# Summing the relation layer's edge tiles in pairs in TensorE's accumulator, on one NeuronCore

### What is the reference?

```python
def _L3_gnn_ref(node_repr, weight, bias, edge_index, edge_types):
    h_all = jnp.einsum('ni,roi->rno', node_repr, weight)
    src, dst = (edge_index[0], edge_index[1])
    msgs = h_all[edge_types, src]
    messages = jax.ops.segment_sum(msgs, dst, num_segments=node_repr.shape[0])
    return messages + bias
...
x = x + _L3_gnn_ref(_layernorm(x, axis=-1), L3_gnn_weight, L3_gnn_bias, edge_index, edge_type_8)
```

### What does the change do?

The number of tiles per block is rounded up to an even number, so that both tiles of a pair belong to the same block: ST goes from 416 to 440, and with it the gathers, the one-hot matrices and the matmuls. The second matmul of a pair accumulates onto the first in the same part of the PSUM bank. VectorE adds once per pair: 220 adds instead of 416, and it reads the block's place once per pair, four pairs at a time. The map has one entry per pair. In the sort, block sizes are rounded to 256 slots.

```diff
--- before.py
+++ after.py
@@ -33,7 +33,7 @@
 ET = -(-(EC + 1) // U) * U
 R = 16
 RING = 32
-ST = -(-((E + T * 127) // 128) // R) * R
+ST = -(-((E + T * 255) // 256) // 2) * 4
 G = 5
 EPS = 1e-5
 WT = 8
@@ -1210,7 +1210,7 @@
 
 
     QUAD, BANKS, AHEAD = 4, 8, 20
-    assert ST % RING == 0
+    assert ST % QUAD == 0
     with ExitStack() as ctx:
         sb, ps, sem = bufs(nc, ctx, tag)
         idx = sb("idx", [128, ST], I32)
@@ -1219,7 +1219,8 @@
         pp = ps("pp", [128, BANKS, 512])
         staged, hot_ready, multiplied, added = sem("staged"), sem("hot_ready"), sem("multiplied"), sem("added")
         gathered = g.moved
-        before = [g.count(j, 16 * (ST // RING)) - 16 * (ST // RING) for j in range(RING)]
+        turns = [16 * len(range(j, ST, RING)) for j in range(RING)]
+        before = [g.count(j, turns[j]) - turns[j] for j in range(RING)]
         block = ctx.enter_context(stage(nc, g))
 
         @block.sync
@@ -1248,10 +1249,10 @@
                 j = n % RING
                 pe.wait_ge(gathered[j], 16 * (n // RING + 1) + before[j])
                 pe.wait_ge(hot_ready, n // QUAD + 1)
-                half = slice(n % 2 * width, (n % 2 + 1) * width)
                 if n % 2 == 0 and n >= 2 * BANKS:
                     pe.wait_ge(added, n // 2 - BANKS + 1)
-                last = nc.tensor.matmul(pp[0:P, n // 2 % BANKS, half], hot[:, j, :], got[:, j, :], start=True, stop=True)
+                last = nc.tensor.matmul(pp[0:P, n // 2 % BANKS, 0:width], hot[:, j, :], got[:, j, :],
+                                        start=(n % 2 == 0), stop=(n % 2 == 1))
                 if n % 2 == 1:
                     last.then_inc(multiplied, 1)
 
@@ -1265,21 +1266,20 @@
         def _(dve):
             for n in range(0, AHEAD, QUAD):
                 one_hots(n)
-            for n in range(ST):
-                if n % QUAD == 0:
-                    keys = load_keys(nc, mybir.EngineType.DVE, g.kmap, n, QUAD, T)
-                    if n + AHEAD < ST:
-                        done = n + AHEAD + QUAD - RING
-                        if done > 0:
-                            dve.wait_ge(multiplied, done // 2)
-                        one_hots(n + AHEAD)
-                dve.drain()
-                half = slice(n % 2 * width, (n % 2 + 1) * width)
-                dve.wait_ge(multiplied, n // 2 + 1)
-                part = row(acc, keys[n % QUAD], 0, width)
-                last = nc.vector.tensor_tensor(part, part, pp[0:P, n // 2 % BANKS, half], ALU.add)
-                if n % 2 == 1:
-                    last.then_inc(added, 1)
+            for n in range(0, ST, 2):
+                pair = n // 2
+                if pair % QUAD == 0:
+                    several = min(QUAD, ST // 2 - pair)
+                    keys = load_keys(nc, mybir.EngineType.DVE, g.kmap, pair, several, T)
+                if n % QUAD == 0 and n + AHEAD < ST:
+                    done = n + AHEAD + QUAD - RING
+                    if done > 0:
+                        dve.wait_ge(multiplied, done // 2)
+                    one_hots(n + AHEAD)
+                dve.drain()
+                dve.wait_ge(multiplied, pair + 1)
+                part = row(acc, keys[pair % QUAD], 0, width)
+                nc.vector.tensor_tensor(part, part, pp[0:P, pair % BANKS, 0:width], ALU.add).then_inc(added, 1)
 
 
 def store(nc, g, tag, dram, src, width, done=None, value=16):
@@ -1995,7 +1995,7 @@
         self.key, self.pos, self.pad, self.tmp, self.hot, self.run, self.one = (
             sb(m, [128, ET]) for m in ("key", "pos", "pad", "tmp", "hot", "run", "one"))
         self.each = sb("each", [128, 5, ET], BF16)
-        self.tiles, self.padrow = sb("tiles", [1, ST]), sb("padrow", [128, 1])
+        self.tiles, self.padrow = sb("tiles", [1, ST // 2]), sb("padrow", [128, 1])
         self.total, self.nt, self.ends, self.starts, self.off = (
             sb(m, [128, T]) for m in ("total", "nt", "ends", "starts", "off"))
         self.sums = sums
@@ -2072,20 +2072,20 @@
         if i == self.OFFSETS:
             dve.wait_ge(self.summed, 1)
             nc.vector.tensor_scalar(off[:, :], self.sums[:, 0, 0:T], -1.0, None, ALU.add)
-            nc.vector.tensor_scalar(nt[:, :], self.sums[:, 1, 0:T], 1.0 / 128, 63.5 / 128, ALU.mult, ALU.add)
+            nc.vector.tensor_scalar(nt[:, :], self.sums[:, 1, 0:T], 1.0 / 256, 127.5 / 256, ALU.mult, ALU.add)
             dve.drain()
             self.round(dve, nt[:, :])
             nc.vector.tensor_tensor_scan(ends[:, :], g.ones[:, 0:T], nt[:, :], 0.0, ALU.mult, ALU.add)
             dve.drain()
             nc.vector.tensor_tensor(starts[:, :], ends[:, :], nt[:, :], ALU.subtract)
             dve.drain()
-            nc.vector.scalar_tensor_tensor(out=off[:, :], in0=starts[:, :], scalar=128.0, in1=off[:, :],
+            nc.vector.scalar_tensor_tensor(out=off[:, :], in0=starts[:, :], scalar=256.0, in1=off[:, :],
                                            op0=ALU.mult, op1=ALU.add)
             dve.drain()
         if i in self.RANKS:
             k = self.RANKS.index(i)
             nc.vector.tensor_scalar(self.hot[:, :], key[:, :], float(k), None, ALU.is_equal)
-            nc.vector.scalar_tensor_tensor(out=self.tiles[:, :], in0=g.iota[0:1, :], scalar=starts[0:1, k:k + 1],
+            nc.vector.scalar_tensor_tensor(out=self.tiles[:, :], in0=g.iota[0:1, 0:ST // 2], scalar=starts[0:1, k:k + 1],
                                            in1=self.tiles[:, :], op0=ALU.is_ge, op1=ALU.add)
             dve.drain()
             nc.vector.tensor_tensor_scan(self.run[:, :], self.one[:, :], self.hot[:, :], 0.0, ALU.mult, ALU.add)
@@ -3407,7 +3407,7 @@
         g.iota_p = sb("iota_p", [128, 1])
         g.ones = sb("ones", [128, ST])
         g.zeros = sb("zeros", [128, 264])
-        g.kmap = sb("kmap", [1, ST], I32)
+        g.kmap = sb("kmap", [1, ST // 2], I32)
         g.dinv1 = sb("dinv1", [128, T])
         g.dinv2 = sb("dinv2", [128, T])
         asb, _, _ = bufs(nc, ctx, "added")
```

### What did one profiled run look like?

One profiled execution on the slowest core, in us unless ns is written; L12 is line 12 of the kernel. 1 busy time (PEld: TensorE's weight loads), 2 busy tenths in 40 slices (PEclk: granted clock), 3 DMA queues, 4 the chain that ended last, 5 costly groups with the idle time before them and its releaser, 6 DMA issues.

```text
span 3980.9 us, 49159 instructions
## 1 busy us (share of the span) xinstructions
PE 3028.0 (76%) x16267; PEld 2191.3 (55%) x16268; DVE 1732.8 (44%) x4534; ACT 1016.6 (26%) x2169; POOL 2356.9 (59%) x1904
## 2 busy tenths in 40 slices
PE   4999965377777884996399999989997445556698
PEld 2555554256457554885278888865543233334465
DVE  4555545735576764002711112234443334445354
ACT  2666632213556440332401100012210000001121
POOL 6888878888676776777756665520003666663121
PEclk9999996668999985998699999989998666676799
DMA  7663232122657554787253343311125333336332
GB/s 256 191 188 68 5 39 1 0 18 21 164 144 190 121 126 112 211 218 201 27 168 131 126 142 124 130 48 52 52 83 163 90 96 89 97 89 140 103 125 78
DMA packets 285285, 440.65 MB, mean 111 GB/s; under 512 B 167167, under 2 KB 213651, under 8 KB 271461
## 3 DMA queue, kind: packets, MB, share of 16 engines
q1 hardware_dynamic: 119554, 285.09, 22.7%
q0 software_dynamic: 164640, 147.91, 19.1%
q10 hardware_dynamic: 864, 4.80, 0.3%
HBM read 319.49 MB, written 117.63 MB: 110 GB/s over the span
## 4 chain that ended last, share of the span: by engine, by line
PE 40%; POOL 20%; DVE 14%; issue 11%; DVEq 5%; DMA 4%; another core or an unknown queue 3%; SPq 1%; ACT 1%; ACTq 0%; POOLq 0%; PEldq 0%
POOL count_cells L484 16%; PE g_acc L2230 12%; PE f2m_pR L2928 4%; POOL weight_cells L1193 3%; DVE X L1280 3%; PE f2m_pR L2900 3%; PE f3e_pH L3332 3%; PE f1e_pH L2659 3%; PE g3g_pp L1254 3%; PE f3e_pY L3341 3%; PE f1e_pY L2682 2%; DVEq L1280 2%; PE g_acc L1772 2%; DVEq L1276 1%
## 5 line engine op out<-in xcount | busy, mean ns | idle before, releaser
L1193 POOL DMA_INDIRECT weight_cells<-added_weight,added_row x391 | 631.1, 1614 | 230.1 <-issue 117.9
L1241 POOL DMA_INDIRECT g3g_got<-relations,g3g_idx x416 | 401.4, 965 | 604.6 <-ACTq L101 418.1
L484 POOL DMA_INDIRECT count_cells<-cells_count,added_row x391 | 653.5, 1671 | 153.8 <-issue 118.5
L2230 PE MATMUL g_acc<-g_H,g_blocks 125*125 125x256 f32 x2500 | 561.6, 383 | 20.3 <-DMA g_blocks<-weight_cells 12.0
L1254 PE MATMUL g3g_pp<-g3g_got,g3g_hot 128*125 128x256 f32 x832 | 309.4, 516 | 295.2 <-DVE X L1280 151.9
L2131 POOL DMA_INDIRECT slots_dram<-sort_rec,sort_row x392 | 378.5, 966 | 252.6 <-DMA slots_dram<-sort_rec,sort_row 118.8
L2230 PEld LDWEIGHTS g_acc<-g_H,g_blocks 125*125 125x125 f32 x2500 | 468.8, 189 | 94.3 <-issue 25.5
L1254 PEld LDWEIGHTS g3g_pp<-g3g_got,g3g_hot 128*125 128x125 f32 x832 | 187.9, 249 | 417.1 <-issue 355.4
L1280 DVE TENSOR_TENSOR X<-X,g3g_pp 125x256 f32 x416 | 175.1, 421 | 341.8 <-issue 186.1
L1030 ACT ACTIVATE X<-same_scores 128x128 bf16<-128x128 f32 (+7 forms) x392 | 255.0, 650 | 218.8 <-PE same_scores L1019 189.7
L1844 ACT CAST g_blocks<-g_blocks 128x3125 f16<-128x3125 uint16 x85 | 236.2, 2794 | 30.9 <-DMA g_blocks<-count_cells 29.9
(11 more groups left out here) (733 smaller groups left out, 5480.3 us busy)
## 6 DMA issues: line engine op xcount, KB each, us to landing
g_blocks<-weight_cells SPq DMA_DIRECT2D x49, 1562.5 KB
g_blocks<-count_cells SPq DMA_DIRECT2D x85, 781.2 KB, 11.3
weight_cells<-edges_stripe POOLq DMA_DIRECT2D x25, 1562.5 KB
f1e_w<-in_L_ffn_w SPq DMA_DIRECT2D x68, 512.0 KB
relations<-f2m_ys SPq DMA_DIRECT2D x25, 896.0 KB
f_w<-in_L_ffn_w SPq DMA_DIRECT2D x16, 1024.0 KB
count_cells<-edges_XT POOLq DMA_DIRECT2D x19, 781.2 KB
f1e_b<-in_L_ffn_b SPq DMA_DIRECT2D x68, 128.0 KB
```

The source lines that it names most:

```text
L484: pool.indirect_dma_start(out=rows, out_offset=bass.IndirectOffsetOnAxis(ap=g.cell_row[:, t:t + 1], axis=0), in_=g.cell_count[:, t:t + 1], ...
L1193: pool.indirect_dma_start(out=rows, out_offset=bass.IndirectOffsetOnAxis(ap=g.cell_row[:, t:t + 1], axis=0), in_=g.cell_weight[:, t:t + 1] ...
L1241: pool.indirect_dma_start(out=got[:, j, :], out_offset=None, in_=table[:, :], in_offset=bass.IndirectOffsetOnAxis(ap=idx[:, n:n + 1], axis ...
L2230: last = nc.tensor.matmul(acc[0:P, i % 3, 0:D], blocks[0:P, i % BLOCKS, t * P:(t + 1) * P], H[p][0:P, t, :], start=(t == 0), stop=(t == T ...
```

### How fast was the old version?

| | before |
|---|---|
| median of 3 runs | 3983.05 us (3981.53 to 3984.12) |
| time of the profiled execution | 3982.67 us |
| its span in the trace | 3980.9 us |
| GpSimd gathers of the stage, L1241 | 416, busy 401.4 us |
| TensorE matmuls of the stage, L1254 | 832, busy 309.4 us |
| VectorE adds of the stage, L1280 | 416, busy 175.1 us |
| VectorE one-hot instructions of the stage, L1261 | 104, mean 680 ns |
| stretch from the first gather to the last add | 3039.1 to 3643.5 us |

### What was predicted before the run?

Layer 3's gather and sum, paced by VectorE, was to become bound by 440 gathers at 1.25 us, ending at 3594 against 3643.5: 49 us less, 5 given back, so 3983 - 44 = 3939 us, between 3925 and 3958.

### Did it help?

New time over old: 1.0034, so close to no change.

The kernel became slightly slower. In runs side by side it took 3998.01 us (median of 10) against 3982.77 us for the kernel before, a ratio of 1.0034 with a 95% interval of 1.0024 to 1.0043, which is about 13.5 us more. The profiled execution after took 3992.67 us, its span is 3990.9 us.

A forecast was written before the change was run, and what follows sets the result against it.

The forecast's parts named there:

- VectorE sets its pace: Layer 3's gather and sum: VectorE paces it; with fewer adds its time per tile falls from 1.43 to some 0.75 us.
- GpSimd waiting for VectorE: Layer 3's gathers: GpSimd held up behind VectorE, the gather at 3109.64 starting 0.12 us after the add at 3109.52.
- the pauses of GpSimd go, and 440 gathers take 550 us: Layer 3's gathers: with VectorE below GpSimd, 440 unhindered gathers take 550 us, the last ending near 3590.
- 1.25 us of an unhindered gather: Layer 3's gathers on GpSimd: one comes every 0.95 + 0.30 = 1.25 us when unhindered.
- 4 us from the end of the gathers to the end of the stage: Layer 3's tail: landing, one pair of matmuls and an add, from near 3590 to 3594.
- 5 us given back: Allowance in layer 3 for VectorE's pauses during the experts' loads, when the 32-tile ring fills, and for the tail: 5 us.
- the forecast's own way to slower: Layer 3: VectorE's pauses come with time and transfers; 24 tiles at 1.43 us add 34 us, 4017 us; slower 0.06.
- The two matmuls of a tile: TensorE in layer 3: two matmuls of 0.51 us per tile stay below the 1.25 us of a gather.
- The sort's side: The change's effect on the sort: hidden or a few us.

### Why was the prediction wrong?

**The main cause.** The stage is paced by its gathers, one per tile: GpSimd takes 1.25 us for each, and on top of that come some 83 us of pauses and tail that the change didn't remove. The stage took 604.4 us before for 416 tiles (416 x 1.25 = 520 us, and 84.4) and 632.4 us after for 440 (550 us, and 82.4). The change adds 24 gathers at 1.25 us, 30 us, and takes away 196 adds, which shortened the rest by 2 us. With the change cut back to 416 tiles the kernel took 0.9963 of the time before (0.9946 to 0.9979) and its stage 602.6 us; with its 440 tiles the kernel took 1.0034 (1.0024 to 1.0043): the 24 tiles cost 28 us, 1.2 us each. With 440 tiles and the adds per tile put back the kernel took 1.0065 (1.0037 to 1.0093), its stage 645.6 us. So halving the adds is worth between 2 us (stage of 416 tiles before, and in pairs) and 13 us (stage of 440 tiles with and without them), and in kernel time about 12 us with overlapping intervals. Ahead of the stage some 14 us were gained, which brings 28 us down to the 13.5 measured; 5 us of them are a map of 220 entries instead of 416 in layer 1, the rest isn't located.

**The step that failed: "VectorE sets its pace", so that GpSimd runs freely once VectorE has half the adds.** The forecast took 253 of 500 us of VectorE's idle time, which the trace could put down to no engine, for VectorE's own cost per instruction, and let it fall with the number of adds from 1.43 to 0.75 us per tile. For one part of it that reading was right: in eleven stretches before the change, 243 us in all, VectorE's register instructions took 0.7 us instead of 0.06 and its adds came every 2.7 us. These stretches are gone after the change, and the idle time labelled "issue" fell from 163.6 to 35.9 us. But the stage got no faster per tile. VectorE was now idle for 369.8 us instead of 274.5 before its adds, 256.7 us of it labelled "remote" instead of 89.4, waiting for the signal that TensorE has finished a pair. At 3283.4 us an add of VectorE and a gather of GpSimd that need the same pair start within 0.12 us of each other, 32 us after the records put the end of that pair's matmuls. That both are held by one signal was to be seen before the change too: a gather at 3109.64 started 0.12 us after an add at 3109.52, which takes 0.42 us and so hadn't ended yet. The forecast read it as GpSimd waiting for VectorE, but the code has no such wait: the gathers wait for TensorE alone. The semaphore of TensorE's pairs was updated at 3109.39 us, just ahead of both: the two had a common cause.

**The step "the pauses of GpSimd go, and 440 gathers take 550 us."** The 1.25 us of an unhindered gather was right, and is the larger part of the pace. The term that was too small is what comes on top: 4 us from the end of the gathers to the end of the stage and 5 us given back, against 82.4 us measured. GpSimd's pauses over the stage were 60.0 us before, 59.6 after and 59.2 with the adds per tile put back, so they follow neither the adds nor the 24 further tiles. The stage took 632 us and not 560.

**What delays the signals.** With the gathers replaced by plain loads from SyncE of the same 128 KB per tile, with the same matmuls, adds and one-hot matrices, the stage took 214 us instead of 632 and the kernel 3612.81 us beside 3987.11 us; TensorE and VectorE can do a tile in 0.49 us. All 220 of TensorE's pairs then have their semaphore update within 0.05 us of their recorded end, while with the gathers it is 15 of 220. So the gathers through GpSimd hold up both the issue and the signals. The rest of the trace of the kernel after agrees, in other stages and on other semaphores: of TensorE's signals with no indirect transfer of GpSimd begun in the 2 us before, 654 of 659 are on time in this sense; beside GpSimd's long indirect transfers of the first 980 us, 1.67 us each on average, 839 of 995; beside its scatters of layer 2, 0.97 us each, 50 of 146. (A missing update counts as late here.) That speaks against a cause in this stage's own semaphores, or in the rows that the plain loads took instead.

Three ways in which the gathers might do it were tried and gave nothing: gathers of half the bytes (stage 636.0 us), at most four gathers under way (639.9 us), and matmuls of 64 columns instead of 256 (636.4 us). Nor is it the clock: a pair took 2.04 us where the granted clock was 0.50 and 0.86 us where it was 0.95, which is 1.02 and 0.43 us per tile, both below 1.25. What it is in GpSimd's indirect transfers that makes the signals late stays open. The Trainium skill offers a candidate: "SBUF — State Buffer", section "SBUF: two separate sides", says that a VectorE operation with two SBUF inputs and a GpSimd operation that reads SBUF exclude each other for a whole instruction. The one-hot instruction has two such inputs, but no run here shows it held up: it takes 678 ns with the gathers and 676 ns without them, and the semaphore's update itself is late, before VectorE has anything to start.

**The rival that came nearest** was the forecast's own way to slower, every tile keeping its 1.43 us, with 4017 us. The stage did keep 1.44 us per tile, yet the 24 tiles cost 28 us and not 34, and what was gained ahead of the stage wasn't in it; so its 4017 us is 19 us above the measured time. It was given 6%; the rows spoke for more, since nothing in them showed that GpSimd's pauses would go with VectorE's idle time.

**What held.** The two matmuls of a tile never set the pace. The sort's side was worth a few us where it can be seen (5.1); up to 14 us were gained ahead of the stage in all.

### What carries over to other kernels?

Idle time that the profile puts down to "issue" or "remote" belongs to nobody until a count is shown to scale it. Even where it goes with the instructions, as a part did here, it is only worth something if no other wait fills its place. When two engines wake within a tenth of a microsecond, look up in the code which semaphore both wait for before calling one the cause of the other. And padding that makes two units of work fit together is paid in the unit of the slowest stage, here 24 gathers at 1.2 us against 196 adds that were worth 2 to 13 us in all.

### What did the runs show of the hardware?

While GpSimd gathered, a pair's add began long after the recorded end of its matmuls: the median of these lags in the trace after is 18.7 us, 95% are under 36.4 us, and the longest is 42.6 us (they include VectorE's own delay when it is behind). With plain loads the median is 0.77 us and the longest 4.0 us. VectorE's register instructions, 57 ns in the median, took 0.6 to 1.4 us for 84 of 416 adds in the kernel before and for none in the others. An indirect gather of 128 rows took GpSimd 963 ns for 512 bytes a row and 966 ns for 1024, while plain loads of the same size brought 440 tiles in 214 us. With these loads TensorE's granted clock was 0.99 and 1.00 of full, its level of 2.4 GHz, with TensorE busy 97 and 95 us in each 100; with the gathers it was 0.64 over 500 us, with TensorE busy 251, a mixture of that level and 1.2 GHz. The windows of the two kernels (us, busy time of PE, PEld, DVE, ACT and POOL with counts, granted clock, DMA share, GB/s), with plain loads:

```profile
3060.00:3160.00 100.00, 96.83 (x418) 75.39 (x419) 75.55 (x154) 0.00 (x0) 0.00 (x0) 0.99 0.89 275
3160.00:3260.00 100.00, 95.12 (x408) 71.89 (x407) 74.83 (x153) 0.00 (x0) 0.00 (x0) 1.00 0.87 266
```

and the kernel after:

```profile
3100.00:3600.00 500.00, 250.53 (x710) 170.06 (x709) 130.23 (x265) 0.00 (x0) 343.04 (x356) 0.64 0.33 93
```
